# Moving the last chunk of the shared hidden layer from before the expert loop to behind it

## The diff under test

Gate and up of chunk 2 of the last sample (24 matmuls), its sigmoid, product and hi/lo split are taken from ahead of the expert loop and put behind it. Behind the loop `down` of the last sample is cut in two: chunks 0 and 1 first, chunk 2 later, and the last four tiles are woven between the twelve others on TensorE, on VectorE and in the order of stores. Since the weights and activations of chunk 2 must now live through the loop, three loop buffers (sigc, ysb, hTb) move to other addresses, and the read of the last sample's za moves from the end of the loop to behind six of the eight zb reads.

```diff
@@ -192,9 +192,13 @@
         (xt, xTb, hrow), x_end = place((
             ("xt", [P, SLOTS, ROW], U32), ("xTb", [P, 2, NT, P], BF16), ("hrow", [P, 2, IT * P], BF16)), held)
         assert x_end <= _end
-        (sigc, ysb, hTb), loop_end = place((
-            ("sigc", [P, 2, I], F32), ("ysb", [P, SLOTS, N], BF16), ("hTb", [P, 2, IT, P], BF16)), sig_end)
-        assert loop_end <= sig_end + 2 * NT * GU * 4
+        last_z = LT * last_b
+        (sigc,), sigc_end = place((("sigc", [P, 2, I], F32),), hT_end)
+        assert sigc_end <= sig_end
+        (ysb,), ysb_end = place((("ysb", [P, SLOTS, N], BF16),), top + last_z * N * 2)
+        assert ysb_end <= za_end
+        (hTb,), hTb_end = place((("hTb", [P, 2, IT, P], BF16),), lnT_end + ORDER[IT - 1] * L * 4)
+        assert hTb_end <= lnT_end + LAST_K * L * 4
         (epack, slot_rows, slot_sum, tf, digits, big, big2, limit, over), big_end = place((
             ("epack", [P, NQ], F32), ("slot_rows", [P, SLOTS, NQ], F32), ("slot_sum", [P, SLOTS], F32),
             ("tf", [P, NE], F32),
@@ -225,7 +229,7 @@
 
         def gate_bank(b, c):
             if b == last_b:
-                return bank[2 if c == 1 else 0]
+                return bank[0 if c == 0 else 2]
             return bank[0 if c == 1 else 2]
 
         def up_bank(b, c):
@@ -315,14 +319,14 @@
 
             for b in range(last_b):
                 load_za(b)
-            sp.wait_ge(s["cgu"], NE)
-            load_za(last_b)
             sp.wait_ge(s["cy"], NE)
             for r in range(SLOTS):
                 sp.wait_ge(s_yd[r], 16 * len(range(r, NE, SLOTS)))
             for i in range(0, TT, 2):
+                if i == LT:
+                    load_za(last_b)
                 sp.dma_start(zb[:, i:i + 2], zt[1, :, i:i + 2]).then_inc(s_zb[i // 2], 16)
-            for t in range(TT):
+            for t in [0, 1, 2, 3, 12, 4, 5, 13, 6, 7, 14, 8, 9, 15, 10, 11]:
                 if t < LT * last_b:
                     sp.wait_ge(s["comb"], t + 1)
                 else:
@@ -608,7 +612,7 @@
             def wide_free(b, c, half_):
                 n = IT * b + c
                 if b == last_b and c == 2:
-                    pe.wait_ge(*((s["sigd"], IT * b + 1) if half_ == 0 else (s["hid"], IT * b + 1)))
+                    pe.wait_ge(s["ch"], NE - 1)
                 elif b == last_b and c == 1:
                     pe.wait_ge(*((s["sigd"], IT * b) if half_ == 0 else (s["hid"], IT * b)))
                 elif b == last_b:
@@ -642,7 +646,13 @@
                     m = KI[k]
                     mm = three(dst[:, :], hT_hi[0:m, k, tok], hT_lo[0:m, k, tok],
                                sd_hi[0:m, k, :], sd_lo[0:m, k, :], c == 0, c == IT - 1 and b < last_b)
-                if parts[-1] == IT - 1 and b < last_b:
+                if parts[-1] == IT - 1 and b == last_b:
+                    t = LT * b + j
+                    pe.wait_ge(s_za[b], 16)
+                    pe.wait_ge(s_zb[t // 2], 16)
+                    pe.matmul(dst[:, :], identb[:], za[:, t, :], start=False, stop=False)
+                    mm = pe.matmul(dst[:, :], identb[:], zb[:, t, :], start=False, stop=True)
+                if parts[-1] == IT - 1:
                     mm.then_inc(s["dm"], 1)
 
             pe.wait_ge(s["hot"], 1)
@@ -763,8 +773,6 @@
                 mm.then_inc(s["cxt"], 1)
 
             def wide(u, v, e):
-                if isinstance(u, int) and u == 1:
-                    pe.wait_ge(s["hid"], IT * NB)
                 pe.wait_ge(s["xev"], u + 1)
                 at_least(pe, s["ch"], u - 1)
                 for half_ in range(2):
@@ -804,12 +812,8 @@
 
             pe.wait_ge(s["lgshift"], 2 * NB)
             pe.wait_ge(s["place"], NB)
-            wide_shared(last_b, 2, 0)
-            wide_shared(last_b, 2, 1, range(0, 2))
             rows_in(0, 0, 0)
-            wide_shared(last_b, 2, 1, range(2, NT))
             pe.wait_ge(s["hid"], IT * last_b + 2)
-            pe.wait_ge(s["sigd"], IT * NB)
             pe.wait_ge(s["packed"], 1)
             pe.wait_ge(s["wgu_in"], 16 * KP)
             pe.wait_ge(s["wgu2_in"], 16 * (NT - KP))
@@ -837,20 +841,26 @@
                 pe.matmul(dst[:, :], identb[:], za[:, t, :], start=True, stop=False)
                 pe.matmul(dst[:, :], identb[:], zb[:, t, :], start=False, stop=True).then_inc(s["zsum"], 1)
 
-            def routed_last(j):
-                t = LT * last_b + j
-                dst = down_bank(last_b, j)
-                pe.wait_ge(s_za[last_b], 16)
-                pe.wait_ge(s_zb[t // 2], 16)
-                pe.matmul(dst[:, :], identb[:], za[:, t, :], start=False, stop=False)
-                pe.matmul(dst[:, :], identb[:], zb[:, t, :], start=False, stop=True).then_inc(s["dm"], 1)
-
-            for j in (2, 3, 0, 1):
-                down(last_b, j)
-            for t in range(LT * last_b):
-                routed(t)
-            for j in range(LT):
-                routed_last(j)
+            wide_shared(last_b, 2, 0)
+            wide_shared(last_b, 2, 1)
+            before_c2 = range(IT - 1)
+            only_c2 = range(IT - 1, IT)
+            down(last_b, 0, before_c2)
+            down(last_b, 1, before_c2)
+            down(last_b, 2, before_c2)
+            routed(0)
+            routed(1)
+            down(last_b, 3, before_c2)
+            pe.wait_ge(s["hid"], IT * NB)
+            routed(2)
+            routed(3)
+            down(last_b, 0, only_c2)
+            for j in range(1, LT):
+                for t in range(2 * j + 2, 2 * j + 4):
+                    routed(t)
+                down(last_b, j, only_c2)
+            routed(10)
+            routed(11)
 
         @block.scalar
         def _(act):
@@ -907,6 +917,8 @@
                 m = KI[ORDER[c]]
                 act.wait_ge(s["sgate"], n + 1)
                 at_least(act, s["hlo"], n - 1)
+                if b == last_b and c == IT - 1:
+                    act.wait_ge(s["ch"], NE)
                 act.activation(sig[0:m, n % 2, :], gate_bank(b, c)[0:m, :], ACT.Sigmoid).then_inc(s["sigd"], 1)
 
             def hidden_high(b, c):
@@ -914,6 +926,8 @@
                 m = KI[ORDER[c]]
                 act.wait_ge(s["hid"], n + 1)
                 at_least(act, s["dm"], LT * b)
+                if b == last_b and c == IT - 1:
+                    act.wait_ge(s["cy"], NE)
                 if n == 0:
                     act.wait_ge(s["split_lo"], 1 + IT)
                 act.copy(hT_hi[0:m, ORDER[c], :], sig[0:m, n % 2, :]).then_inc(s["hhi"], 1)
@@ -1036,8 +1050,6 @@
             gate_shared(last_b, 1)
             hidden_high(last_b, 0)
             hidden_high(last_b, 1)
-            gate_shared(last_b, 2)
-            hidden_high(last_b, 2)
 
             def sigmoid(u, v):
                 act.wait_ge(s["cgu"], u + 1)
@@ -1057,6 +1069,7 @@
                 if not known or 2 <= u <= NE + 1:
                     hidden_out(u - 2, r % 2)
 
+            act.wait_ge(s["hlo"], IT * last_b + 2)
             for r in range(SLOTS):
                 step(0, r)
             with act.Fori(1, QN) as q:
@@ -1065,6 +1078,8 @@
             for u in range(SLOTS * QN, NE + 2):
                 step(u // SLOTS, u % SLOTS)
 
+            gate_shared(last_b, IT - 1)
+            hidden_high(last_b, IT - 1)
 
         @block.vector
         def _(dve):
@@ -1455,11 +1470,9 @@
                     rows_out(u + 1, (r + 1) % SLOTS)
 
             rows_out(0, 0)
-            shared_hidden(last_b, 2)
-            step(0, 0)
-            hidden_low(last_b, 2)
-            for u in range(1, 2 * SLOTS):
-                step(u // SLOTS, u % SLOTS)
+            for q in range(2):
+                for r in range(SLOTS):
+                    step(q, r)
             with dve.Fori(2, QN) as q:
                 for r in range(SLOTS):
                     step(q, r)
@@ -1474,10 +1487,17 @@
                 V.scalar_tensor_tensor(out=acc[:, t, :], in0=bank[Z_BANK[t % len(Z_BANK)]][:, :], scalar=tg[:, 1:2],
                                        in1=acc[:, t, :], op0=ALU.mult, op1=ALU.add).then_inc(s["comb"], 1)
 
-            for t in range(LT * last_b):
+            shared_hidden(last_b, 2)
+            hidden_low(last_b, 2)
+            for t in range(4):
                 add_routed(t)
-            for j in range(LT):
+            shared_out(last_b, 0)
+            for j in range(1, LT):
+                add_routed(2 * j + 2)
+                add_routed(2 * j + 3)
                 shared_out(last_b, j)
+            add_routed(10)
+            add_routed(11)
 
 
 def kernel(x, ctx_1024, g_xattn, g_ffn, L0_xattn_Wq, L0_xattn_bq, L0_xattn_Wk, L0_xattn_bk, L0_ffn_router_w,
```

## What the kernel has to compute

```python
# attention: the 512 features of a sample mix by a softmax over themselves
query = einsum('bnc,dc->bnd', ctx, Wq) + bq;  key = einsum('bnc,dc->bnd', ctx, Wk) + bk
x = x + tanh(g_xattn) * einsum('bln,bmn->blm', layernorm(x), softmax(query @ key.T))
# expert layer on h = layernorm(x), hidden width 352
shared_out = (sigmoid(h @ shared_gate.T) * (h @ shared_up.T)) @ shared_down.T      # float32
weights = softmax(h @ router_w.T); top_w, top_idx = top_k(weights, 2)
de[e]   = (sigmoid(h16 @ w_gate[e].T) * (h16 @ w_up[e].T)) @ w_down[e].T           # bfloat16
routed  = sum over the 2 chosen e of top_w * de[e]
x = x + tanh(g_ffn) * (h + shared_out + routed)
```

## The kernel as it stood

| what | before |
|---|---|
| time, median of 3 runs | 320.33 us |
| time of the profiled execution | 320.33 us |
| its span | 318.6 us |
| PE busy | 295.3 us (93%) |
| VectorE busy | 212.9 us (67%) |
| chain that ended last: PE / issue / VectorE / GpSimd | 72% / 9% / 7% / 6% |
| gate and up of the expert loop (L772), share of that chain | 15% |
| narrow of the expert loop (L789), share of that chain | 8% |

### One profiled run, no edit

The page is one execution under the profiler, slowest core; times in us unless marked ns, Lnnn a source line. Parts: engine busy times, 40 slices in busy tenths (PEclk is TensorE's granted clock), DMA queues, the critical chain, the costliest instruction groups (busy, mean ns, idle before and its releaser), DMA issues.

```text
span 318.6 us, 6145 instructions
## 1 busy us (share of the span) xinstructions
PE 295.3 (93%) x1595; PEld 208.9 (66%) x1608; DVE 212.9 (67%) x580; ACT 132.7 (42%) x236; POOL 156.2 (49%) x235
## 2 busy tenths in 40 slices
PE   8588779999999999999999999899999999999990
PEld 3346567787777767777887787666566666665730
DVE  0659778568764548776874787577677677676093
ACT  2346358822566842642823732243333433433000
POOL 3804996284930383194178173055565655566200
PEclk9979979999999999999999999999999999999997
DMA  7999499411152011002983992333434333339498
GB/s 240 353 228 287 95 209 215 182 69 66 66 164 103 0 68 66 0 2 31 210 190 87 205 205 70 100 101 105 130 99 119 112 99 107 124 86 317 149 379 323
DMA packets 30484, 45.90 MB, mean 144 GB/s; under 512 B 2880, under 2 KB 20032, under 8 KB 30464
## 3 DMA queue, kind: packets, MB, share of 16 engines
q1 hardware_dynamic: 19888, 27.66, 28.8%
q0 software_dynamic: 10432, 17.99, 24.1%
q10 hardware_dynamic: 144, 0.00, 0.0%
HBM read 39.58 MB, written 14.72 MB: 170 GB/s over the span
## 4 chain that ended last, share of the span: by engine, by line
PE 72%; issue 9%; DVE 7%; POOL 6%; ACT 2%; DMA 2%; DVEq 0%; SPq 0%; POOLq 0%; ACTq 0%
PE bank L772 15%; PE bank L515 12%; PE bank L516 11%; PE bank L517 11%; PE bank L789 8%; POOL xg L434 5%; PE bank L510 4%; PE bank L527 4%; PE bank L762 3%; PE bank L780 2%; PE bank L650 1%; DMA xg<-lnb,slot 1%; DVE acc L1474 1%; POOL hT_lo L423 1%; DVE prob L1109 1%
## 5 line engine op out<-in xcount | busy, mean ns | idle before, releaser
L1045 ACT ACTIVATE sigc<-bank 128x352 f32<-128x352 f32 x39 | 18.1, 464 | 55.0 <-PE bank L772 55.0
L494 POOL DMA_INDIRECT z<-ysb,desti x36 | 36.5, 1013 | 8.6 <-issue 8.3
L434 POOL DMA_INDIRECT xg<-lnb,slot x32 | 31.7, 991 | 9.9 <-issue 7.3
L772 PE MATMUL bank<-wgu_lo,xTb 128*128 x156 | 36.0, 313 | 0.0
L772 PE MATMUL bank<-wgu_hi,xTb 128*128 x156 | 36.0, 313 | 0.0
L1438 DVE TENSOR_TENSOR hrow<-sigc,bank 128x352 bf16<-128x352 f32 x39 | 20.3, 521 | 23.0 <-ACT sigc L1045 22.2
L1444 DVE TENSOR_SCALAR ysb<-bank,wt 128x512 bf16<-128x512 f32 x39 | 29.2, 748 | 3.6 <-PE bank L789 2.7
L515 PE MATMUL bank<-lnT_hi,sgu_lo 128*128 128x512 f32 (+2 forms) x72 | 29.6, 411 | 1.7 <-DVE lnT_lo L1146 1.7
L789 PE MATMUL bank<-wd_sb,hTb 128*128 (+1 forms) x106 | 29.4, 380 | 0.7 <-issue 0.2
L517 PE MATMUL bank<-lnT_hi,sgu_hi 128*128 128x512 f32 (+2 forms) x72 | 28.4, 394 | 0.0
L516 PE MATMUL bank<-lnT_lo,sgu_hi 128*128 128x512 f32 (+2 forms) x72 | 28.4, 394 | 0.0
(11 more groups left out here) (190 smaller groups left out, 687.4 us busy)
## 6 DMA issues: line engine op xcount, KB each, us to landing
xt<-xg SPq DMA_DIRECT2D x39, 129.0 KB
xT_raw<-xT SPq DMA_DIRECT2D x4, 1024.0 KB, 7.2
acc<-x SPq DMA_DIRECT2D x4, 1024.0 KB, 9.4
out<-acc SPq DMA_DIRECT2D x16, 256.0 KB, 4.0
wgu_lo<-wguT POOLq DMA_DIRECT2D x2, 1408.0 KB, 13.5
wgu_hi<-wguT POOLq DMA_DIRECT2D x2, 1408.0 KB, 13.8
cx<-ctxT SPq DMA_DIRECT2D x4, 512.0 KB, 3.7
wd_sb<-wdT POOLq DMA_DIRECT2D x2, 1024.0 KB, 10.8
```

What stands on the lines that cost most here:

```text
L434: nc.gpsimd.indirect_dma_start(out=xg, out_offset=bass.IndirectOffsetOnAxis(ap=slot[:, c, j:j + 1], axis=0), in_=lnb[c][:, j, :], in_offse ...
L494: nc.gpsimd.indirect_dma_start(out=z, out_offset=bass.IndirectOffsetOnAxis(ap=desti[:, r:r + 1], axis=0), in_=ysb[:, r, :], in_offset=None ...
L772: mm = pe.matmul(bank[2 * v + half_][:, 0:I], xTb[:, v, k, :], wgu(k, bass.ds(e, 1), half_ * I, I), start=(k == 0), stop=(k == NT - 1))
L1045: act.activation(sigc[:, v, :], bank[2 * v][:, 0:I], ACT.Sigmoid).then_inc(s["csig"], 1)
```

## On the chip

Change in run time: +1.0%.

The kernel after takes 321.69 us (median of 14 runs, 320.18 to 324.22) against 319.41 us for the kernel before (14 runs on the same chip, 316.58 to 322.24). The ratio is 1.0104, with a 95% interval of 1.0075 to 1.0134: slower by some 3.3 us. These two medians alone are only 2.3 us apart (0.7%); of the kernel after 31 executions are on record, and 29 of them, without the two longest, have a median of 322.11 us. The profiled execution took 324.84 us, its span is 323.1 us.

What follows compares the result with a forecast made beforehand. The prediction took TensorE to set the pace inside the expert loop, so only start and tail count: 320.33 + 0.4 (start) + 1.0 (tail) = about 321.7 us, range 319.4 to 323.8.

Steps and rivals of the forecast that it cites:

- the 1.4 us of the sum: Whole kernel: +0.4 us at the loop's start and +1.0 us in the tail, added to 320.33 us.
- the first rows come when GpSimd's scatters are done: Start of the loop: the rows land at about 200.16 us whatever TensorE does, as GpSimd's scatters lie before them.
- the clock would fall and the first steps run at half clock: Loop's start: TensorE idle for nearly 5.5 us, then the first 3 to 4 us at half clock, losing 1 to 1.7 us.
- the first gate and up matmuls could start about 0.85 us earlier: Loop's start: without chunk 2 the first wide can start about 0.85 us earlier, no more.
- the net: Loop's start: earlier first wide set against the half-clock loss, about +0.4 us.
- the first store comes about 1.4 us later: Tail: 6 more matmuls at 0.23 us come ahead of the first identity matmul, so the first store is about 1.4 us later.
- chunk 2 makes TensorE's tail longer and puts the last add 2.3 us later: Tail: 5.6 us more on TensorE, its tail ending near 315.1 us, the last add near 316 us, 2.3 us later.
- part of it comes back because stores no longer queue behind the adds: Tail: with adds spread wider the last store lands sooner after its add; no size of its own.
- za in the tail costs something: Tail: za of the last sample now also moves there; no size of its own.
- the +1.0 us: Tail: total counted for later adds, the part that comes back at the stores, and za moving there, +1.0 us.
- the 5.6 us of chunk 2 behind the loop: Tail: chunk 2 puts 5.6 us of work on TensorE behind the loop.

## Review

### Why the prediction was right, and which terms were mis-sized

The forecast was 321.7 us, 1.4 us slower than the 320.33 us known then. The direction is right, and 321.69 us lies in the range; but the kernel before took 319.41 us beside it, so the slowdown is 3.3 us by the ratio (1.0104, 1.0075 to 1.0134) and 2.3 us by the two medians, against the 1.4 us of the sum. That 321.7 us was hit almost to the digit is luck: the kernel before turned out 0.9 us faster than its first three runs had it. Two terms were too small.

**The cause.** Two things of about the same size. First, with chunk 2 gone from ahead of the loop TensorE stood idle for 4.74 us before the first rows came, and its granted clock fell to 0.50 (1.2 GHz): the stretch from the first rows' transposes to the first matmul behind the loop grew from 93.74 to 95.16 us. With 18 throwaway matmuls in that gap the clock stayed at 1.00, the stretch was 93.78 us, and the whole kernel fell from 1.0104 to 1.0014 of before. Second, the 512 KB read of the last sample's za moved from under the loop's last steps into the tail, the stretch from that first matmul to the end. Moving it alone in the kernel before took the tail from 24.70 to 26.63 us (in an execution of 324.55 us, long for what lies ahead of the loop), leaving it out of the kernel after took the tail from 26.40 to 25.28 us, and the ratio from 1.0104 to 1.0031. It reaches the end in two ways, and the later one counts. The zb reads behind it land later: TensorE waited 1.05 us for that of tile 12, VectorE made its last 12 adds without a gap from that tile on, and the end came 2.7 us behind the last of them. And the transfers have more to move: with the reads in the order of use the wait was gone, but the DMA engines were then busy from 304 to 318 us and the tail was 26.94 us. Over all eight kernels, these two and the six variants of them, the four loops that began at half clock last 94.9 to 96.0 us and the four others 93.6 to 94.3; the five tails with the late read last 26.4 to 27.1 us and the three without it 24.7 to 25.3.

**The start, step by step.**
- That the first rows come when GpSimd's scatters are done, whatever TensorE does: right. TensorE finished at 196.42 us plus 0.39 and waited until 201.54.
- That the clock would fall and the first steps run at half clock: right. The windows show 0.50 from 202 to 206 us; the eight gate and up matmuls of the first step took 2.35 us and of the second 1.82 us, against 1.19 and 1.30 us in the kernel before. That is 1.7 us, the upper end of the 1 to 1.7 us of the forecast. TensorE had stood idle for 4.74 us, and not for nearly 5.5.
- That the first gate and up matmuls could start about 0.85 us earlier, to set against it: this term was mis-sized. They started 1.80 us after the first transposes began, before it was 1.92 us. The gain was 0.12 us, since the transposes themselves ran at half clock (0.59 us for four instead of 0.40) and two of them stand with VectorE's copy between them in that path. Even at full clock the gain was only 0.4 us (1.52 us), as the second tile of rows had not landed. So the net, measured over the whole loop, is +1.4 us and not +0.4.

The Trainium skill, TensorE: Matmul & The Clock Gate, section "Loop structure matters more than you think", shows a long wait for a transfer ahead of the matmuls of each output tile as the pattern that drops the clock to half. This trace agrees: 4.74 us of waiting, then PEclk 0.50. The same page, section "Wait — 56ns, not 53.3ns?", puts the distance of back-to-back matmuls at columns over 1.2 GHz when cold; for 352 columns that makes 293 ns as an estimate, and the trace has 2.35 us for eight, 294 ns each.

**The tail, step by step.**
- That the first store comes about 1.4 us later: right (1.35 us).
- That chunk 2 makes TensorE's tail longer and puts the last add 2.3 us later: too small. It came 3.9 us later. 1.05 us of that was a wait that was not foreseen: tile 12, now fifth, needs the seventh zb read. With the read of za left out the wait was gone and the last add came 2.8 us later than before; the 0.5 us that then still lie over the forecast are not accounted for.
- That part of it comes back because stores no longer queue behind the adds: right. From the last add to the end it is 2.7 us instead of 4.9.
- That za in the tail costs something: it was named and got no size of its own within the +1.0 us. This is the term that was mis-sized. Left out, it gave back 1.12 us. With the reads put in the order of use the wait for tile 12 vanished and the last add ended 1.2 us earlier, but the tail did not shrink (26.94 us): the DMA engines were busy from 304 to 318 us, and 0.5 MB at 347 to 405 GB/s are 1.3 to 1.5 us, as an estimate from these rates. The tail grew by 1.7 us and not by 1.0.
- What the 5.6 us of chunk 2 behind the loop cost: little that shows. With them but without the za read the tail was 25.28 us, against 24.70 us; without them but with the woven order and the za read it was 26.60 us, as TensorE then waited for the zb reads instead (3.02 and 2.07 us).

The Trainium skill, DMA: Bandwidth & Descriptors, section "Specifications", gives 435 GB/s as the ceiling of the fabric to SBUF. The stores of the kernel before ran at up to 407 GB/s, close under it, which fits a tail that ends with its bytes, as that one did.

**What stays open.** The sum of the two stretches, 1.42 + 1.70 = 3.1 us, fits the ratio (3.3 us) better than the medians (2.3 us). The single parts fit less well. Keeping the clock up recovered 0.9% (2.9 us) where its stretch shortened by 1.4 us and its tail, at 27.06 us, was 0.7 us longer. Leaving chunk 2 out of the kernel before, clock fallen, lost 0.14% (0.4 us) where the stretch grew by 2.3 us. Moving only the read cost 0.4% (1.2 us) with an interval that just reaches 1, where the tail grew by 1.9 us. The intervals are 0.3 to 0.4% wide to each side, and each stretch is from one execution. So both causes are shown, each by taking it out of the kernel after (1.0014 and 1.0031, with intervals that end below that of 1.0104), but the share of each is known to no better than 1 to 2 us.

### What to carry to other kernels

Work that stands in a wait is free where it is and may even be holding TensorE's clock up: before moving it away, price the idle gap that it leaves. Here 18 throwaway matmuls in the gap were cheaper than a start of the loop at half clock. A buffer move that pushes a read out of the shade of a loop into a tail full of transfers can cost what its bytes take (512 KB, 1.1 to 1.9 us here), so look at where a transfer runs and at what stands in the queue behind it, and not only at who waits for it. The time from the last add to the end told the two limits apart: 2.7 us where the adds set the end, 4.4 to 6.1 us where stores had queued, and there an add that ended a microsecond earlier changed the queue and not the end.

### What the runs showed of the hardware beyond that

The clock also falls in the first 50 us, and not in every execution alike. The rows of slices of before and of the kernel with throwaway matmuls, where both run the same program (slices of 8 us):

```profile
PEclk9979979999999999999999999999999999999997
```

```profile
PEclk9999989999999999999999999999999999999999
```

In the first, TensorE idled 2.1 us from 14.3 us on and then ran the stretch of 18 to 20 us at 0.50; in the second it idled 2.4 us and the stretch from 16 to 20 us was at 1.00. The same four matmuls took 3.34 us in the first and 1.88 us in the second. The first rows' transposes came at 200.16 us in the one and at 197.76 us in the other. A lower clock goes with a longer run: of 33 executions of the kernel before, the five with a mean clock of 0.980 or 0.981 had spans of 318.9 to 320.4 us, and the five with 0.993 or more 315.7 to 317.3 us.

Reads and stores together moved less than stores alone: 347 GB/s with both in flight against 405 GB/s in the next stretch, both with the DMA engines fully busy (the kernel after with the reads in the order of use). The reads have rows of 1 KB and the stores rows of 2 KB; no run tells whether the mix or the shorter rows cost the rate.
